# A four-layer selective scan with routed experts: the slots of a step are redrawn, and the first tile is used first

## The edit

The slots of the pieces of the next step are moved. GpSimd makes dbu for the states 2, 4, 8 and 14 instead of 2, 6, 9 and 12, four slots ahead instead of three. The addition that forms delta stays on VectorE behind the scan of slot 12; GpSimd's product du = delta u moves from slot 12 to slot 10 of its own stream. On ScalarE the second half of z goes from PSUM through Silu directly, without a copy. At the start, the weights that the first tile needs are loaded first and tile 0 goes through its front part before tiles 1 and 2 are brought in; the load of the residual and the zeroing of the sorted rows are split into parts that are issued from within the steps. At the end, GpSimd's statistics of the last group stand between two halves of a scatter.

```diff
-AT_U0 = (14, 15)
+AT_U0 = (13, 15)
...
-AT_SILU = 4
-AT_X, AT_HIGH = 6, 6
+AT_SILU = 3
+AT_X, AT_HIGH = 5, 6
...
-AT_REST, AT_MID, AT_REST2, AT_LOW = 7, 8, 8, 9
-AT_DELTA, AT_PARTS = 9, 10
-AT_EXP, AT_LN = 11, 12
-AT_SUM, AT_DU = 12, 12
+AT_REST, AT_MID, AT_REST2, AT_LOW = 6, 6, 7, 7
+AT_DELTA, AT_PARTS = (7, 9), 9
+AT_EXP, AT_LN = 10, 10
+AT_SUM, AT_DU = 12, 10
...
-ON_POOL = (2, 6, 9, 12)
-SKIP_AT = 4
+ON_POOL = (2, 4, 8, 14)
+SKIP_AT = 10
...
-POOL_AHEAD = 3
+POOL_AHEAD = 4
...
+ZERO_PARTS, ZERO_FROM = 9, 9
+RESIDUAL_PER_STEP = 2
...
@@ SyncE, the loads
+            sp.dma_start(x_stage[:, 0], x_t[0]).then_inc(x_loaded[0], 16)
+            for dst, src in ((ident_sb[:, :], ident), (w_u_sb[:, 0:1], w_u[:, 0:1]), (conv_place(0, 1), conv_rows(0, 1)),
+                             (chan_sb[:, :, :, :], chan)):
+                sp.dma_start(dst, src).then_inc(w_first, 16)
...
-            sp.dma_start(residual[:, :, 0:D_MODEL], x.rearrange("s (b p) d -> p (s b) d", p=P)).then_inc(residual_loaded, 16)
...
+                for t in range((s - 1) * RESIDUAL_PER_STEP, s * RESIDUAL_PER_STEP):
+                    if 0 <= t < tiles:
+                        load_residual(t)
+                if ZERO_FROM <= s < ZERO_FROM + ZERO_PARTS:
+                    zero_part(s - ZERO_FROM)
+
+            load_x(2, 0)
             sp.wait_ge(w_loaded, 16 * WEIGHT_DMAS)
-            for t in range(2, STREAMS + 1):
-                load_x(t, t - 2)
...
@@ TensorE, a step
+                    if n == AT_U0[1] and not is_last(s, 2):
+                        finish_u(s + 2, k + 2, 0)
                     if n < LAG and not is_step(s, 0):
                         sum_states(s - 1, D_STATE - LAG + n)
...
-                    if n == SKIP_AT + 1:
-                        add_skip(s, k)
...
+                    if n == SKIP_AT:
+                        add_skip(s, k)
...
@@ TensorE, the start
-            pe.wait_ge(w_loaded, 16 * WEIGHT_DMAS)
-            for p in range(STREAMS - 1):
-                project_in(p, p)
+            pe.wait_ge(w_first, 16 * FIRST_DMAS)
+            project_in(0, 0)
             pe.wait_ge(taps_ready, D_CONV)
             pe.wait_ge(skip_made, 1)
...
+            for p in range(1, STREAMS - 1):
+                project_in(p, p)
             project_u(1, 1, 0)
...
@@ ScalarE
-                act.wait_ge(z_taken, 2 * p + 2)
-                act.activation(z_gate[:, k % 2], z_raw[:, :, :], ACT.Silu).then_inc(z_ready, 1)
+                act.wait_ge(z_mm, 2 * p + 2)
+                act.activation(z_gate[:, k % 2, 1, :], ps_j[:, :], ACT.Silu).then_inc(z_taken, 1)
+                act.wait_ge(z_taken, 2 * p + 1)
+                act.activation(z_gate[:, k % 2, 0, :], z_raw[:, :], ACT.Silu).then_inc(z_ready, 1)
...
-            for p in range(STREAMS - 1):
-                take_in(p, p)
+            act.wait_ge(w_first, 16 * FIRST_DMAS)
+            take_in(0, 0)
...
+            for p in range(1, STREAMS - 1):
+                take_in(p, p)
```

More of the change, by code:

```diff
@@ L160, in layer_stack_moe @@
         ps_t, hid_banks = quarters[0:2], quarters[2:4]
-        z_raw, conv = sp_exp, sp_relu
+        z_raw, conv = sp_exp[:, 0, :], sp_relu
         w_u_sb = ch[:, 0].rearrange("p h t -> p (h t)").rearrange("p (l e) -> p l e", l=LAYERS)
@@ L215, in layer_stack_moe @@
         expert_of = sb("expert_of", [P, sorted_blocks], I32)
-        names = ["w_loaded", "bias_loaded", "x_loaded0", "x_loaded1", "zeroed", "a_neg", "a_ready",
+        names = ["w_first", "w_loaded", "bias_loaded", "x_loaded0", "x_loaded1", "zeroed", "a_neg", "a_ready",
                  "in_mm", "out_mm", "u_mm", "z_mm", "x_mm", "delta_mm",
@@ L229, in layer_stack_moe @@
                  "x2_ready", "stats2", "mv2", "var2_s", "pow2_s", "rstd2_s", "o_ready"]
-        (w_loaded, bias_loaded, x_loaded0, x_loaded1, zeroed, a_neg, a_ready,
+        (w_first, w_loaded, bias_loaded, x_loaded0, x_loaded1, zeroed, a_neg, a_ready,
          in_mm, out_mm, u_mm, z_mm, x_mm, delta_mm,
@@ L248, in layer_stack_moe @@
         out_scattered = [sem(f"out_scattered{i}") for i in range(GROUP_BUFS)]
-        WEIGHT_DMAS = 12
+        FIRST_DMAS, WEIGHT_DMAS = 4, 10
         MAX_FOUND = 3
@@ L296, in _ @@
         def _(sp):
[L297 to L301, removed]
+            taps_of_layer = D_CONV * D_INNER
@@ new lines, in conv_rows, with conv_place @@
+            def conv_rows(lo, hi):
+                return conv_w.rearrange("(a f) -> a f", a=1)[:, lo * taps_of_layer:hi * taps_of_layer].to_broadcast(
+                    [P, (hi - lo) * taps_of_layer])
+            def conv_place(lo, hi):
+                return conv_w_sb[:, lo:hi].rearrange("p l c e -> p (l c e)")
+            sp.dma_start(x_stage[:, 0], x_t[0]).then_inc(x_loaded[0], 16)
+            for dst, src in ((ident_sb[:, :], ident), (w_u_sb[:, 0:1], w_u[:, 0:1]), (conv_place(0, 1), conv_rows(0, 1)),
+                             (chan_sb[:, :, :, :], chan)):
+                sp.dma_start(dst, src).then_inc(w_first, 16)
@@ L302, in _ @@
+            for dst, src in ((w_z_sb[:, :, :], w_z), (w_x_sb[:, :, :, :], w_x), (minus_sb[:, :], minus),
+                             (w_delta_sb[DT_ROWS, :, :], w_delta), (a_sb[:, :], a_log), (sel_sb[:, :, :], sel),
+                             (w_u_sb[:, 1:LAYERS], w_u[:, 1:LAYERS]), (conv_place(1, LAYERS), conv_rows(1, LAYERS)),
                              (w_out_sb[:, :, :, :], w_out), (w_r_sb[:, :], w_r)):
                 sp.dma_start(dst, src).then_inc(w_loaded, 16)
-            for t in range(2):
-                sp.dma_start(x_stage[:, t], x_t[t]).then_inc(x_loaded[t], 16)
+            sp.dma_start(x_stage[:, 1], x_t[1]).then_inc(x_loaded[1], 16)
@@ L306, in _ @@
             sp.dma_start(b_r_sb[:, :], b_r.rearrange("(a e) -> a e", a=1).to_broadcast([P, EXPERTS])).then_inc(bias_loaded, 16)
-            sp.dma_start(residual[:, :, 0:D_MODEL], x.rearrange("s (b p) d -> p (s b) d", p=P)).then_inc(residual_loaded, 16)
             sp.wait_ge(zeroed, 1)
-            sp.dma_start(sorted_x.ap().rearrange("(b p) d -> p b d", p=P),
-                         zero_rows[:, :].unsqueeze(1).to_broadcast([P, sorted_blocks, ROW])).then_inc(pad_zeroed, 16)
+            zero_blocks = sorted_blocks // ZERO_PARTS
@@ L313, in store_c, with load_residual, zero_part @@
+            def load_residual(t):
+                sp.dma_start(residual[:, t * BLK:(t + 1) * BLK, 0:D_MODEL], x_t[t]).then_inc(residual_loaded, 16)
+            def zero_part(i):
+                sp.dma_start(sorted_x.ap()[i * zero_blocks * P:(i + 1) * zero_blocks * P].rearrange("(b p) d -> p b d", p=P),
+                             zero_rows[:, :].unsqueeze(1).to_broadcast([P, zero_blocks, ROW])).then_inc(pad_zeroed, 16)
             def store_c(p, k):
@@ L353, in _ @@
                 load_c(0, 0, n)
+            for t in range(3, STREAMS + 1):
+                load_x(t, t - 2)
             for s in range(steps):
@@ L382, in project_in @@
                     wait(pe, in_ready, p)
+                    if p > 0:
+                        pe.wait_ge(sp_abs, 4)
                 else:
@@ L424, in project_u @@
                 if h == 0:
-                    pe.wait_ge(in_ready, min(max(p + 2, STREAMS - 1), steps) if isinstance(p, int) else p + 2)
+                    if is_step(p, 0):
+                        pe.wait_ge(in_ready, 1)
+                    else:
+                        pe.wait_ge(in_ready, min(max(p + 2, STREAMS - 1), steps) if isinstance(p, int) else p + 2)
                     if layer_of(k - 3) == LAYERS - 1 and not (isinstance(p, int) and p < 3):
@@ L527, in step @@
                             subtract_parts(s + 1, k + 1, 1)
-                        if n in (AT_DELTA, AT_DELTA + 1):
-                            project_delta(s + 1, k + 1, n - AT_DELTA)
+                        if n in AT_DELTA:
+                            project_delta(s + 1, k + 1, AT_DELTA.index(n))
+                    if n == SKIP_AT:
+                        add_skip(s, k)
                     if n == AT_IN and not is_last(s, STREAMS - 1):
@@ L533, in step @@
                         project_out(s - 1)
[L534 to L538, removed]
-            pe.wait_ge(w_loaded, 16 * WEIGHT_DMAS)
-            for p in range(STREAMS - 1):
-                project_in(p, p)
+                    if n == AT_U0[0] and not is_last(s, 2):
+                        project_u(s + 2, k + 2, 0)
+            pe.wait_ge(w_first, 16 * FIRST_DMAS)
+            project_in(0, 0)
             pe.wait_ge(taps_ready, D_CONV)
@@ L547, in _ @@
                 finish_u(0, 0, h)
+            pe.wait_ge(w_loaded, 16 * WEIGHT_DMAS)
             for h in range(HALVES):
@@ L656, in take_u, with take_z @@
                 act.activation(conv[:, h, :], ps_j[:, :], ACT.Identity, bias=chan_of(k, h, CONV_B)).then_inc(u_taken, 1)
[L658 to L662, removed]
+            def take_z(p):
+                wait(act, delta_ready, p)
+                act.wait_ge(z_mm, 2 * p + 1)
```

(41 more changed lines are left out.)

## The program it belongs to

```python
def mamba_layer(x, wi, cw, cb, wx, wdt, bdt, Alog, Dp, wo):      # D_INNER 256, D_STATE 16
    u, z = jnp.split(jnp.einsum('bld,ed->ble', x, wi), 2, axis=-1)
    u = silu(causal_conv(u, cw, cb))                             # 4 taps
    x_dbl = jnp.einsum('bld,ed->ble', u, wx)                     # dt (64), B (16), C (16)
...
    delta = softplus(jnp.einsum('blr,dr->bld', dt, wdt) + bdt)
    dA = jnp.exp(jnp.einsum('bld,dn->bldn', delta, -jnp.exp(Alog)))
    dBu = jnp.einsum('bld,bln->bldn', delta * u, Bm)
    # over l: h = dA * h + dBu;  y = sum over n of h * C
    y = (y + u * Dp) * silu(z)
    return jnp.einsum('bld,ed->ble', y, wo)

# x: (32 sequences, 256, 128)
x1 = layernorm(x + four_mamba_layers(x))
out = layernorm(x1 + top1_of_8_experts(x1) * max_prob)           # 128 -> 512 -> 128, gelu
```

## Where the time went without the edit

| what | value |
|---|---|
| median of 3 runs | 3862.51 us (3860.05 to 3863.45) |
| the profiled execution | 3860.51 us |
| span of its trace | 3858.7 us |
| busy VectorE (DVE) | 3455.8 us, 90% |
| busy GpSimd (POOL) | 3369.3 us, 87% |
| busy TensorE (PE) | 3295.1 us, 85% |
| busy ScalarE (ACT) | 2333.2 us, 60% |

### Its profile

The page is one execution under the profiler, slowest core; times in us unless marked ns, Lnnn a source line. Parts: engine busy times, 40 slices in busy tenths (PEclk is TensorE's granted clock), DMA queues, the critical chain, the costliest instruction groups (busy, mean ns, idle before and its releaser), DMA issues. The chain is left out here.

```text
span 3858.7 us, 37088 instructions
## 1 busy us (share of the span) xinstructions
PE 3295.1 (85%) x8972; PEld 1454.8 (38%) x8972; DVE 3455.8 (90%) x2525; ACT 2333.2 (60%) x3512; POOL 3369.3 (87%) x1563
## 2 busy tenths in 40 slices
PE   2889989899898988999889998999988999886276
PEld 1333333333333333333333333333333333334276
DVE  0999999999999999999999999999999999998145
ACT  1666666666666666666666666666666666662044
POOL 0999999999999999999999999999999999995457
PEclk9999999999999999999999999999999999997588
DMA  7333333333333333333333333333333333332111
GB/s 192 94 94 103 102 103 102 93 104 106 105 102 93 102 103 103 103 93 107 105 103 102 91 103 103 102 104 93 103 102 100 102 94 99 103 100 71 33 53 54
DMA packets 223507, 378.24 MB, mean 98 GB/s; under 512 B 25222, under 2 KB 52233, under 8 KB 222896
## 3 DMA queue, kind: packets, MB, share of 16 engines
q1 hardware_dynamic: 218928, 367.25, 33.0%
q0 software_dynamic: 4352, 8.47, 0.7%
HBM read 358.17 MB, written 17.97 MB: 97 GB/s over the span
## 5 line engine op out<-in xcount | busy, mean ns | idle before, releaser
L1065 POOL TENSOR_TENSOR ch<-h_state,c_bcast 128x1024 f32<-128x1024 f32 x1024 | 2462.5, 2422 | 237.3 <-DVE h_state L879 234.4
L879 DVE TENSOR_TENSOR_SCAN h_state<-ps_decays,dbu 128x1024 f32<-128x1024 f32 x1024 | 2317.3, 2278 | 76.3 <-ACT ps_decays L720 76.3
L487 PE MATMUL ps_sum<-ch,ident_sb 128*128 128x512 f32 x4096 | 1920.3, 596 | 21.2 <-DVE gated L851 20.6
L720 ACT ACTIVATE ps_decays<-delta,a_sb 128x510 f32<-128x510 f32 x2048 | 1322.2, 679 | 934.7 <-DVE h_state L879 932.5
L487 PEld LDWEIGHTS ps_sum<-ch,ident_sb 128*128 128x128 f32 x4096 | 763.1, 190 | 848.7 <-issue 816.8
L868 DVE TENSOR_TENSOR dbu<-du,ps 128x1024 f32<-128x1024 f32 x768 | 922.3, 1201 | 31.5 <-PE ps L479 31.5
L1075 POOL TENSOR_TENSOR dbu<-du,b_bcast 128x1024 f32<-128x1024 f32 x256 | 602.8, 2355 | 0.1
L479 PE MATMUL ps<-bc_parts,sel_sb 96*128 96x512 bf16 x768 | 296.0, 385 | 274.7 <-DVE dbu L868 273.6
L416 PE MATMUL ps<-layer_in,w_tap_sb 128*128 128x512 f32 (+3 forms) x1024 | 483.4, 595 | 3.0 <-ACT sp_relu L702 1.4
L416 PEld LDWEIGHTS ps<-layer_in,w_tap_sb 128*128 128x128 f32 x1024 | 195.8, 191 | 251.0 <-issue 249.2
L479 PEld LDWEIGHTS ps<-bc_parts,sel_sb 96*128 96x128 bf16 x768 | 74.1, 97 | 568.6 <-DVE dbu L868 402.0
(11 more groups left out here) (115 smaller groups left out, 2047.4 us busy)
## 6 DMA issues: line engine op xcount, KB each, us to landing
c_bcast<-bc_hbm SPq DMA_DIRECT2D x1024, 256.0 KB, 3.3
b_bcast<-bc_hbm SPq DMA_DIRECT2D x256, 256.0 KB, 4.0
sorted_x<-zero_rows SPq DMA_DIRECT2D x1, 4680.0 KB, 44.6
c_bcast<-sorted_x SPq DMA_DIRECT2D x18, 260.0 KB, 2.8
x_stage<-in_x SPq DMA_DIRECT2D x16, 256.0 KB, 4.1
bc_hbm<-dt_rows SPq DMA_DIRECT2D x64, 64.0 KB, 3.1
h_state<-in_conv_w SPq DMA_DIRECT2D x1, 2048.0 KB, 8.4
h_state<-in_w SPq DMA_DIRECT2D x1, 2048.0 KB, 8.6
```

Source lines behind the costliest of these rows:

```text
L487: last = pe.matmul(ps_y[h], ident_sb[:, :], ch[:, n % RING, h, :], start=(n == 0), stop=(n == D_STATE - 1))
L720: act.activation(ps_decays[:, n % 2, h * T:(h + 1) * T].rearrange("p (s t) -> p s t", s=SPT)[:, :, 1:SEQ], delta[:, k % 2, h, :].rearrange ...
L879: dve.tensor_tensor_scan(h_state[:, n % RING, :], ps_decays[:, n % 2, :], dbu[:, n % RING, :], 0.0, ALU.mult, ALU.add).then_inc(scanned, 1)
L1065: pool.tensor_tensor(ch[:, n % RING], h_state[:, n % RING, :].rearrange("p (h t) -> p h t", h=HALVES), c_bcast[:, n % C_RING, :].unsqueeze ...
```

## Measured

The edit saved 5.0% of the run time.

The kernel with the change takes 3667.23 us (3666.35 to 3670.57) against 3862.98 us before (the median of four runs, one more than in the table above); the ratio is 0.9496, with a 95% interval of 0.9479 to 0.9512.

A forecast was written before the change was run, and what follows sets the result against it. VectorE was taken to set the pace in the steps; 3862.5 us less 88 us from its waits and 33 us from the start gave 3741 us, predicted as 3740 us, range 3710 to 3790.

The forecast's parts named there:

- VectorE as the bound: In the steady part VectorE sets the pace: busy 963 of 1000 us, against TensorE 906 and GpSimd 931.
- At most 1.70 us a step can come back: VectorE's idle times in one 53.31 us step total 1.70 us, so at most 1.70 x 63 = 107 us return.
- Silu one slot earlier, with the gate as cover: On ScalarE, earlier Silu gets the gate, about 1.2 us of VectorE work, as cover for the next decay.
- The logarithm two slots ahead of the addition: The logarithm now runs two slots ahead of delta's addition, acting on VectorE's 0.31 us wait for it.
- A taps product moved away from the broadcasts: Moving a taps product away from the broadcasts acts on VectorE's 0.20 us wait for TensorE's broadcast of B.
- I keep 1.4 us a step because GpSimd must wait for delta: GpSimd waits at slot 10 for delta made at slot 12, so 1.4 us a step is kept, about 88 us.
- the way to a slower kernel: GpSimd's new wait, about 3.2 us, adds to its idle time: step 56.5 us, kernel about 4030 us; chance slower 0.04.
- 33 us from the start: Tile 0 no longer waits for the third tile: about 37 us back, less some 4 us for two tiles behind it.
- The loads spread over later steps should hide: Loads moved from the start into later steps should hide there; no cost was put in the sum.

## Looking back

### Why the time fell by 196 us and the prediction said 123

**The main cause.** VectorE sets the length of a step, and the change took its waits away: a step went from 53.31 to 50.74 us, 158.5 us of the 194.2 us by which the spans differ. Most of it hangs on two sets of slots: the places of the four states whose dbu GpSimd makes, and the slots of Silu, the projection of x, the splits and softplus. With the states put back alone the kernel took 3684.05 us, with the slots put back alone 3722.32 us, with both put back 3824.21 us, against 3667.23 us with the change. With both put back the two waits for decays and the first wait for a broadcast were there again, 1.66 of the 2.57 us a step; that run's step, 53.24 us, also has 0.74 us of a wait for TensorE that only this mixture of old and new slots has.

ScalarE needs 4.65 us for Silu and its two table loads, and in that time no decay is made. With two buffers of decays, the decay ahead of this block must wait for a scan; from there to the decay behind the block ScalarE took 7.28 us, and VectorE ran out of work 0.69 us before. The scan behind the block is on time if Silu starts a slot earlier, with the gate on VectorE as cover. The scan after that was late by 0.50 us only with both sets put back, where it follows the first without a dbu in between. So the two sets cover for each other there.

**VectorE as the bound: right.** It was busy 963 of 1000 us before and up to 1000 after.

**"At most 1.70 us a step can come back": wrong, the step came to 2.57 us.** This is the term that was mis-sized. The cap added up four idle times: 0.20 us for a broadcast, 0.69 and 0.50 us for decays, 0.31 us for the logarithm. It left out the second broadcast wait of the step, which the trace before shows as

```profile
1980.01 1.22 DVE L868 TENSOR_TENSOR dbu<-du,ps 128x1024 f32<-128x1024 f32 x1 [0.22 <-PE ps L479]
```

It left out that each wait breaks the overlap of 0.08 us between two VectorE instructions, 0.40 us for five waits. And it took the work of VectorE as constant, while delta fell from 1.36 to 1.19 us, 0.17 us. These make 1.70 + 0.22 + 0.40 + 0.17 = 2.49 of the 2.57 us; the instructions behind a wait being some hundredths longer (a dbu 1.22 instead of 1.19 us) makes up most of the rest.

**Which part of the change took which wait: in part.** The forecast gave three reasons. Silu one slot earlier, with the gate as cover: right, with the slots put back alone the first wait for a decay returned (0.72 us). The logarithm two slots ahead of the addition: not needed by itself, since in that same run the logarithm was back in its old slot and delta did not wait for it. A taps product moved away from the broadcasts: this was not put back alone. The first broadcast wait returned (0.18 us) with GpSimd's states put back alone, so it hung on these, which the forecast does not mention; the second stayed away in every run, and what removed it is not shown.

**Why delta got shorter: shown.** Delta reads two operands from SBUF, and so do GpSimd's products. With GpSimd's du put back from slot 10 to slot 12, so that it has products to do during the addition, delta took 1.61 us, the product beside it 3.33 us instead of 2.35 us, and the kernel 3693.14 us, 26 us more. The Trainium skill, page "SBUF — State Buffer", says in the section "Who interferes with whom" that a VectorE instruction with two SBUF inputs contends with a GpSimd instruction that reads SBUF, and in the section "SBUF: two separate sides" that whichever comes first has the shared ports for its whole length. The trace agrees with it, nearly to the end of the running product: delta grew by 0.42 us where that product had 0.53 us left, and by 0.17 us in the kernel before, where it had 0.29 us left; the next product grew by about 1 us each time.

**"I keep 1.4 us a step because GpSimd must wait for delta": wrong.** The forecast took 0.3 us a step off the cap for this wait. GpSimd waits 2.3 us a step, less than the 3.2 us that were estimated, but this wait stands in place of its waits for scans (214.8 us before, 4.3 us after) and does not reach VectorE, which has no wait left in the step. It even helps, since GpSimd is idle just while the addition runs. For the same reason the way to a slower kernel, in which the wait comes on top, did not come about.

**"33 us from the start": right in size, half right in its reason.** The steps begin 33.3 us earlier. The forecast had 37 us less 4 for the two tiles put behind; the first delta came 38.4 us earlier (at 56.3 instead of 94.7 us), and 5.1 us of that were lost again. The forecast gave the reason as the order, tile 0 no longer waiting for the third tile. The runs show two reasons, either of which nearly suffices: with the long loads put back to the start and the new order the steps began 26.6 us earlier than before and the kernel took 3678.75 us; with the old order and the loads spread they began 37.0 us earlier and it took 3663.43 us. In the kernel before, TensorE waited 38.22 us for the third tile's load. So the new order does what the forecast said of it, but once the loads are spread it is not needed.

**"The loads spread over later steps should hide": right.** Neither VectorE nor GpSimd has a wait for a load in the steps (100 to 3240 us).

The sum was 88 + 33 = 121 us off 3862.5 us, rounded to 3740; the steps gave 158.5 us where 88 stood, and that is the miss.

### What to carry to other kernels

When one engine sets the pace, price its waits from start to start of its instructions and not from the idle column: a wait also costs the overlap that back-to-back instructions have, and an instruction that another engine holds up may get shorter as well. Cover a long block on a helper engine, such as a function with its table loads, with pieces of the pacing engine that need nothing of it, and test two covers together as well as alone, since each may hide the lack of the other; but a run that mixes old and new slots can have a wait that neither kernel has, so look at what its new waits stand behind. An idle time of another engine can be put where its work would collide with the pacing one.

### What the runs showed of the hardware

- A VectorE addition of two SBUF operands of 128x1024 f32 took 1.19 us with GpSimd idle, 1.36 or 1.61 us beside GpSimd products, of which the running one had 0.29 or 0.53 us left; the product that started during it took 3.3 to 3.4 us instead of 2.35 us. The products dbu on VectorE, which read one operand from PSUM, stayed at 1.19 to 1.22 us beside GpSimd.
- VectorE's instructions overlap by about 0.08 us back to back (a scan of 2.28 us is followed 2.20 us after its start) and lose that where the second one waits.
- A switch of ScalarE's tables cost 1.29 us from the start of the load to the start of the next function (2001.23 to 2002.52 us with the slots of Silu and softplus put back).
